# VectorE's order inside a step of the attention pipeline: low parts and router arithmetic ahead of the score maximum

**Trace summary.** One profiled execution on the slowest core, in us unless ns is written; L12 is line 12 of the kernel. 1 busy time (PEld: TensorE's weight loads), 2 busy tenths in 40 slices (PEclk: granted clock), 3 DMA queues, 4 the chain that ended last, 5 costly groups with the idle time before them and its releaser, 6 DMA issues.

```text
span 2769.6 us, 48148 instructions
## 1 busy us (share of the span) xinstructions
PE 2721.2 (98%) x16465; PEld 2228.0 (80%) x16465; DVE 2009.8 (73%) x3254; ACT 1689.5 (61%) x3241; POOL 1720.9 (62%) x1886
## 2 busy tenths in 40 slices
PE   7789999999999999999999999999999999999998
PEld 5568888888888888888888888888888888888887
DVE  6877777768777777777777778677776867665554
ACT  7766666666666666565666666666666665544443
POOL 6766566666666566666665666665665665654554
PEclk9999999999999999999999999999999999999999
DMA  2113233332333322333232322323323233333332
GB/s 69 40 54 101 76 99 96 92 101 79 99 93 93 102 84 88 96 95 100 83 95 83 106 89 85 103 81 109 94 80 101 78 99 92 93 107 116 104 104 83
DMA packets 251280, 252.32 MB, mean 91 GB/s; under 512 B 15904, under 2 KB 242848, under 8 KB 251040
## 3 DMA queue, kind: packets, MB, share of 16 engines
q1 hardware_dynamic: 251040, 249.25, 29.6%
HBM read 240.66 MB, written 8.52 MB: 90 GB/s over the span
## 4 chain that ended last, share of the span: by engine, by line
PE 92%; issue 3%; DVE 2%; ACT 2%; POOL 1%; DMA 0%; SPq 0%; POOLq 0%; ACTq 0%; DVEq 0%
PE ps_t L670 25%; PE ps_o L704 24%; PE ps_s L670 24%; PE ps_s L764 4%; PE ps_t L774 4%; PE ps_m L549 3%; PE ps_a L746 2%; PE ps_a L748 2%; PE ps_m L607 1%; PE ps_m L567 1%; PE ps_m L622 1%; PE ps_m L614 1%; ACT Pt L928 0%; DVE Pt_lo L1154 0%; DVE negmax L1146 0%
## 5 line engine op out<-in xcount | busy, mean ns | idle before, releaser
L949 DVE SCALAR_TENSOR_TENSOR hf<-hf,ps_s 128x512 f32<-128x512 f32 x512 | 350.2, 684 | 401.5 <-ACT hf L788 400.3
L794 ACT ACTIVATE h_hi<-ps_t 128x512 fp32r<-128x512 f32 x512 | 306.2, 598 | 451.1 <-DVE ps_t L956 451.1
L961 DVE TENSOR_TENSOR h_lo<-ps_t,h_hi 128x512 fp32r<-128x512 f32 x512 | 353.0, 689 | 213.9 <-ACT h_hi L794 207.6
L788 ACT ACTIVATE hf<-ps_s 128x512 f32<-128x512 f32 x512 | 306.3, 598 | 329.8 <-PE ps_s L670 327.7
L1185 POOL TENSOR_TENSOR wg_lo<-stage_w,wg_hi 128x512 fp32r<-128x512 f32 x256 | 337.4, 1318 | 265.5 <-ACT wg_hi L801 264.7
L1250 POOL TENSOR_TENSOR Pt_lo<-Pt 128x512 f16<-128x512 f32 x256 | 289.7, 1132 | 197.9 <-ACT Pt L928 197.0
L704 PE MATMUL ps_o<-h_lo,wd_hi 128*128 128x512 f32 x1024 | 399.9, 390 | 0.0
L704 PE MATMUL ps_o<-h_hi,wd_hi 128*128 128x512 f32 x1024 | 398.5, 389 | 0.9 <-DVE h_lo L961 0.9
L704 PE MATMUL ps_o<-h_hi,wd_lo 128*128 128x512 f32 x1024 | 398.4, 389 | 0.0
L956 DVE TENSOR_TENSOR ps_t<-hf,ps_t 128x512 f32<-128x512 f32 x512 | 356.4, 696 | 48.1 <-PE ps_t L670 7.5
L1185 POOL TENSOR_TENSOR wd_lo<-stage_w,wd_hi 128x512 fp32r<-128x512 f32 x256 | 332.1, 1297 | 87.5 <-ACT wd_hi L801 87.5
(11 more groups left out here) (192 smaller groups left out, 5092.4 us busy)
## 6 DMA issues: line engine op xcount, KB each, us to landing
stage_w<-in_L_ffn_w_gate_dram SPq DMA_DIRECT2D x256, 256.0 KB, 2.7
stage_w<-in_L_ffn_w_up_dram SPq DMA_DIRECT2D x256, 256.0 KB, 3.0
stage_w<-in_L_ffn_w_down_dram SPq DMA_DIRECT2D x256, 256.0 KB, 2.7
cwb<-d_cw SPq DMA_DIRECT2D x64, 256.0 KB, 3.6
X<-in_x_dram SPq DMA_DIRECT2D x32, 256.0 KB, 3.2
C<-in_fside_BxSxS_dram SPq DMA_DIRECT2D x16, 256.0 KB, 3.0
KVM<-in_ctx_dram SPq DMA_DIRECT2D x16, 256.0 KB, 2.8
d_x<-X SPq DMA_DIRECT2D x16, 256.0 KB, 2.9
```

Source lines behind the costliest of these rows:

```text
L788: act.activation(hf[:], ps_g[:], ACT.Tanh, scale=0.5).then_inc(tanh_done, 1)
L794: act.activation(h_hi[f % FC][:], ps_u[:], ACT.Copy).then_inc(hh_done, 1)
L949: dve.scalar_tensor_tensor(out=hf[:], in0=hf[:], scalar=1.0, in1=ps_g[:], op0=ALU.add, op1=ALU.mult).then_inc(gate_done, 1)
L961: dve.tensor_tensor(h_lo[f % FC][:], ps_u[:], h_hi[f % FC][:].bitcast(F32), ALU.subtract).then_inc(hl_done, 1)
```

**Starting point.**

- time, median of 3 runs: 2773.96 us (2772.17 to 2774.82)
- profiled execution, its own time: 2771.69 us
- its span in the profile: 2769.6 us
- TensorE matmul busy: 2721.2 us (98%)
- VectorE busy: 2009.8 us (73%)
- ScalarE busy: 1689.5 us (61%)
- GpSimd busy: 1720.9 us (62%)

**Reference program.**

```python
# cross-attention: x1 = layernorm(x); keys and values: 256 from fside, 256 from ctx
q = (x1 @ Wq + bq).reshape(Bn, Nq, H, D).transpose(0, 2, 1, 3)
attn = jnp.einsum('bhqd,bhkd->bhqk', q, k) * scale
attn = jax.nn.softmax(attn, axis=-1)
out = jnp.einsum('bhqk,bhkd->bhqd', attn, v)
x = x + out @ Wp + bp
# feed-forward on layernorm(x)
router_probs = softmax(x @ w_router);  gate_weights = softmax(x @ w_gating / 0.1)
h = jax.nn.silu(x @ w_gate[e]) * (x @ w_up[e])
cw = router_probs * gate_weights;  cw = cw / (sum(cw) + 1e-09)
out = sum over e of (h @ w_down[e]) * cw[e];  x = x + out
```

**Patch.** Until the feed-forward runs (`f is None`), VectorE takes the router arithmetic and the low part of the previous item directly after the joint of the feed-forward's slots, ahead of the step's table item, of `normalise` and of the score maximum. From the first step of the feed-forward on they stand at the end of the step, where they stood in every step before. No instruction is added, removed or resized.

```diff
+            def low_part(turn, step):
+
+                d, i = item_at(step, -1)
+                if turn.has(d) and by_dve(i):
+                    turn.wait(dve, exp_done, d, i + 1)
+                    slot = i % RING
+                    dve.tensor_tensor(Pt_lo[slot][:], Pt[slot][:], Pt[slot][:].bitcast(BF16)[:, 1::2],
+                                      ALU.subtract).then_inc(lo_dve.sem, 1)
+
@@
                     if f is not None and f % EXPERT == EXPERT - 1:
                         weigh_output(f, 1)
+                    if f is None:
+                        router_weights(turn, step)
+                        low_part(turn, step)
                     name, k, d, one, _ = misc(turn, step)
@@
                         dve.tensor_reduce(negmax[:, (i // 4) % 2, i % 4:i % 4 + 1], score_bank((turn.b + d) * STEPS + i)[:], AX.X, ALU.max,
                                           negate=True).then_inc(max_done.sem, 1)
 
-                    router_weights(turn, step)
-                    d, i = item_at(step, -1)
-                    if turn.has(d) and by_dve(i):
-                        turn.wait(dve, exp_done, d, i + 1)
-                        slot = i % RING
-                        dve.tensor_tensor(Pt_lo[slot][:], Pt[slot][:], Pt[slot][:].bitcast(BF16)[:, 1::2],
-                                          ALU.subtract).then_inc(lo_dve.sem, 1)
+                    if f is not None:
+                        router_weights(turn, step)
+                        low_part(turn, step)
```

**Outcome.** The kernel needs nearly the same time, 0.17% less.

With VectorE's low parts and router arithmetic ahead of the score maximum until the feed-forward runs, the kernel takes 2769.45 us (median of 22 runs, 2767.85 to 2770.97) against 2773.89 us (22 runs, 2771.86 to 2777.63). The ratio is 0.9983, with a 95% interval of 0.9976 to 0.9990: 4.4 us, 0.16%, small but clear of the spread.

A forecast was written before the change was run, and what follows sets the result against it. The prediction took VectorE as the fullest engine ahead of the feed-forward: filled gaps worth 6 to 7 us, less about 2 us for late maxima and unfinished exponentials, net 5 us, from 2774.0 to 2769.0 us, range 2762 to 2776.

The forecast's parts named there:

- main term: Ahead of the feed-forward: low parts fill VectorE's gaps before the score maximum, worth 6 to 7 us by the ratio.
- Only the stage ahead of the feed-forward counts, and what it gains reaches the end: Before the feed-forward's first matmuls at 169.20 us: any gain or loss reaches the end undiminished, and nothing is added later.
- Only VectorE's idle time and what waits for it can change: First stage: no instruction is added or removed, so only VectorE's idle time and its waiters can change; no size given.
- VectorE's idle time ahead of the score maximum, filled with low parts, is worth 6 to 7 us: First stage: 17.1 us of VectorE stops for scores; filling gaps gives 4 to 5 us, or 6 to 7 by ratio.
- TensorE's products are released sooner: First stage: TensorE's product with the values, waiting 6.2 us for low parts, starts sooner; set against later maxima.
- side term: First stage: sooner products, 6.2 us of waits, set against later maxima; about 2 us deducted, also for unfinished exponentials.
- Scores wait longer for their maximum: First stage: TensorE's scores, waiting 2.9 us for a maximum, get it up to 0.8 us later every second step.
- The rival by which the late maxima would outweigh the gain: First stage: 41 low parts delay maxima, about 10 more steps wait 0.8 us, 2782 us; slower by over 0.2%: 0.13.
- The router arithmetic: First stage: moved ahead on VectorE with the low parts; the prediction gave it no term and no size.

**Why the prediction was right in size and wrong in its main term.**

The prediction was 2769.0 us; 2769.45 us was measured, 4.4 us less than before. The main cause is that VectorE makes one result sooner, the last low part of each group of four items. TensorE's product of the exponentials with the values needs it, and VectorE used to make a score maximum first that TensorE needed later. With only this one low part in four items moved, the full kernel took 2769.79 us, the whole gain; TensorE's waits for low parts ahead of the feed-forward fell from 9.8 to 2.2 us there, and to 3.2 us with the whole change. That these shorter waits are what makes the time shorter is shown in a kernel with the feed-forward cut away, at nearly equal clocks. In the full kernel a slightly higher granted clock came with the new order, and the 4.4 us are not split cleanly between the two.

Step by step:

- **Only the stage ahead of the feed-forward counts, and what it gains reaches the end.** This held nearly. TensorE is busy 30.00 us of 30 behind it, before and after; with the last low parts alone moved, the feed-forward began 3.1 us sooner and the span was 2.6 us shorter.
- **Only VectorE's idle time and what waits for it can change.** This left out the granted clock. It was 0.92 ahead of the feed-forward in the trace before, 0.93 with the change and 0.96 with the last low parts alone moved; in that last trace TensorE's matmuls there took 3.3 us less, and its idle time was not shorter.
- **VectorE's idle time ahead of the score maximum, filled with low parts, is worth 6 to 7 us.** This step failed. The gap did close, from 17.7 to 5.1 us (1.4 us of the 17.7 lay behind the start of the feed-forward, where nothing was changed), but closing it is worth nothing by itself. In a kernel with the feed-forward cut away and 512 steps of attention, moving only the low parts that TensorE doesn't need soon halved this gap (80.3 to 41.5 us) and the time stayed (918.15 and 918.65 us), at a clock that was no lower. The step took the fullest engine for the one that sets the pace. VectorE had the most busy time, 771.4 us of 918.8 against 709.5 of TensorE's matmuls, but the chain of waits there went through both engines (35% and 25% of it), and what counted was which result left VectorE first. The Trainium skill, in Perfetto Trace Analysis, Identifying the Most-Contended Engine, advises to optimize the engine with the highest occupancy first, and to judge TensorE there by its use of peak arithmetic and by the busy share of its weight loads. By weight loads the trace agrees that VectorE comes first, 84% against 57%; yet filling its gaps paid nothing, and reordering its work for its reader did. The advice of the Trainium skill on the same page, Optimization Strategy, to find the gaps on the engine and what blocks it, leads to the right row once it is applied to TensorE: 71.0 us of waiting for low parts in that cut kernel.
- **TensorE's products are released sooner.** The prediction had this, with its 6.2 us, as a side term that cancels against others. It is the main gain. With only the last low part of each group first, the cut kernel took 900.58 us, 17.6 us less than in the old order, and 16.2 us less at nearly equal clocks (899.88 and 916.09 us); the waits of the products fell from 71.0 to 19.3 us.
- **Scores wait longer for their maximum.** This held: from 4.5 to 8.1 us in the stage, so 3.6 us come back of the 6.6 us that the products win. 2.0 us more, which the prediction had no term for, go to the transposes of the normalised tokens, which VectorE also makes later. The rival by which the late maxima would outweigh the gain, with 8 us of waits in 10 more steps, and end at 2782 us, came about in part: 5 more waits. A likely reason that it was not more, taken from the kernel's order and not from a run, is that TensorE has two banks of scores there and needs a maximum only two steps on, after the products that were released.
- **The router arithmetic** was left out of the sum, and that was right for this kernel: its only transpose ahead of the feed-forward waited 0.6 us. It isn't right in general. In the cut kernel, with a transpose in every turn, these waits were 21.7 us with low parts first and router arithmetic last and 2.3 us with both first. The median times were 901.32 and 890.46 us, but single executions of the two overlap, so the waits show this better than the times.

So two errors met: a main term for a cause that pays nothing, and a side term that was the cause and was netted away. That the time agreed to half a microsecond is luck: both terms were sized from the same few microseconds of waiting.

All this rests on engines that take their instructions in program order, so that a less urgent instruction ahead holds the urgent one up. The chain of waits before shows it: a maximum from 162.14 us, the low part from 162.74, and the product of TensorE from 164.16. The Trainium skill, PSUM — Partial Sum Buffer, Engine vs sequencer instructions, states that the queue of VectorE is strictly first in, first out and that matmuls start and complete in program order. The three pieces of this chain agree with that.

**What to carry to other kernels.**

Order an in-order engine's work by when its reader needs each result, counted in steps between the two engines, and judge a reordering by the waits of the engine that sets the end, not by the idle time of the fullest engine. Compare executions at equal granted clock as well as medians, for a new order can come with another clock. Where an effect is too small to divide, cut away the stage that dilutes it: 4.4 us in 2774 became 27.7 us in 918, and moving one half of the low parts, then the other, named the cause. A gain found so has still to be weighed by how often its wait occurs in the full kernel, as the router arithmetic shows.

**What the runs showed of the hardware.**

The granted clock of TensorE, as a mean over an execution, moved with the order of work and explains part of the gain, but not most of it.

In the cut kernel, the old order ran at 0.918 to 0.929 in its four executions, the whole change at 0.924 to 0.939. Within one kernel a higher clock came with less time: the old order took 920.82 us at 0.918 and 916.09 us at 0.926, the whole change 894.67 us at 0.924 and 883.71 us at 0.938. At nearly equal clocks the gain remains: the old order at 0.926 took 916.09 us, the last low parts first at 0.927 took 899.88 us, and the whole change at 0.924 took 894.67 us, 21.4 us less where the medians say 27.7. Across orders a higher clock by itself brought nothing: with only the less urgent low parts first it was 0.930 to 0.936, and the times were 918.11 to 923.78 us, against 916.09 to 920.82 us in the old order.

In the full kernel the same holds on a smaller scale. At a mean clock of 0.994, six executions of the kernel before average 2774.05 us, two with the change 2770.61 and three with only the last low parts moved 2770.46: 3.4 and 3.6 us less, where the medians say 4.4 and 5.4. At 0.995 and 0.996, with a single execution of the kernel before at each, the change took 2.3 and 4.0 us less. So an estimate from these executions is that 2 to 4 us belong to the order of work at an unchanged clock, and that the rest, some 1 to 2 us, came with the higher clock. Whether the new order itself raised the clock, by leaving TensorE waiting in fewer places, no run here separates.
